# Attention steps in alternating order of array shapes, with routing and statistics moved

### Which function is being tuned?

```python
def layernorm(x): ...                     # over D, eps 1e-5
h = layernorm(x) * (1 + ca) + sa          # x: (4, 1024, 128) float32, sa .. gb from silu(c) @ wmod
q, k, v = (einsum('BSE,EHK->BSHK', h, w) for w in (w_q, w_k, w_v))      # 16 heads of 64
logits = einsum('BSHK,BMHK->BSHM', q, k) / sqrt(64)                      # causal mask
x = x + ga * einsum('BSHK,EHK->BSE', einsum('BSHM,BMHK->BSHK', softmax(logits + mask, axis=3), v), w_o)
h = layernorm(x) * (1 + cb) + sb
scores = softmax(h @ router_w.T + router_bias)                           # 32 experts
top, at = top_k(scores, 4); top = top / sum(top)
y = sum over the 4 chosen e of top_e * (silu(h @ gate_e.T) * (h @ up_e.T)) @ down_e.T
y = y + silu(h @ sgate.T) * (h @ sup.T) @ sdown.T                        # shared expert, hidden 512
out = x + gb * y
```

### What does the change do?

The even steps keep their order: transposed scores, plain scores, side work, times v. The odd steps take times v first, then side work, plain scores and transposed scores; the queues of ScalarE and VectorE are reordered to match. For query tiles with two plain-score units the diagonal one now comes first. The first half's root, logits and routing move from passes 18, 20 and 26, 27 to 18, 18 and 20, 25 (the router's weights are turned in pass 2), the scatters start two passes earlier at two per step, and `h` of the last batch goes to a spare tile. The second half's statistics move from a block of their own into the routing block, beside the experts' weights. In the experts' block the first rows are fetched ahead of the first two shared weights.

```diff
...
 UNITS = [(ch, kb) for ch in range(CH) for kb in range(CT * (ch + 1))]
 STEPS = len(UNITS)
 MAXIMA = [(t, 0, (t + 1) * P, True) for t in range(CT)] + [
-    m for t in range(CT, TILES) for m in ((t, 0, BANK, False), (t, BANK, (t + 1) * P - BANK, True))]
+    m for t in range(CT, TILES) for m in ((t, BANK, (t + 1) * P - BANK, True), (t, 0, BANK, False))]
 PROJECTIONS = ((KEYS, 0), (QUERIES, 0), (QUERIES, 1), (KEYS, 1))
 PROJECT_AT = (0, 1, 3, 4)
 MAX_TERMS = 1
@@ -42,7 +42,7 @@
 RING = 4
 M_AT, PV_AT = 2, 2
 
-STATS_PASS, ROOT_PASS, LOGIT_PASSES, ROUTE_PASS = 17, 18, (20, 26), 27
+ROUTER_PASS, STATS_PASS, ROOT_PASS, LOGIT_PASSES, ROUTE_PASS = 2, 17, 18, (18, 20), 25
 SCATTER_AT = (ROUTE_PASS + 2) * STEPS + 9
 
 PARTS = 2
@@ -118,7 +118,6 @@
...
-        layernorm_stats(nc, sem, "ln2", xs, mean[1], rstd[1], (slice(PT, PT + TILES), slice(PT + TILES, ALL)))
         h.append(sb("h2_second", [P, PT, D]))
         ht_hi, ht_lo = sb("h2t_hi", [P, B * S], F32R), sb("h2t_lo", [P, B * S], F32R)
         gate_up, down = sb("gate_up", [P, E, 2 * H]), sb("down", [P, E, D])
@@ -281,50 +280,6 @@
...
 
...
@@ -486,7 +441,7 @@
                             nc.gpsimd.affine_select(out=d, in_=d, compare_op=ALU.is_ge, fill=0.0, base=0,
                                                     pattern=[[0, 2], [1, P]], channel_multiplier=-1).then_inc(kept, 1)
                         if it * STEPS + u >= SCATTER_AT:
-                            scatter(2 if kb >= CT * ch else 3)
+                            scatter(2)
 
                 nc.gpsimd.memset(ident[:], 0.0).then_inc(const_steps, 1)
                 pool.wait_ge(const_steps, 1)
@@ -572,8 +527,8 @@
 
                     t, c0, n, diagonal = MAXIMA[m]
                     wait(max_done, it * STEPS + m - (it == 0 and 0 < m < STEPS - M_AT))
-                    if m in (0, CT, CT + 1):
-                        wait(hi_done if MAX_TERMS == 1 else qk_ready, it * 4 + {0: 2, CT: 3, CT + 1: 4}[m])
+                    if m in (0, CT):
+                        wait(hi_done if MAX_TERMS == 1 else qk_ready, it * 4 + {0: 2, CT: 4}[m])
                     width = max(n, 2 * P)
                     qs, ks = slice(t * P, (t + 1) * P), slice(c0, c0 + width)
                     terms = ((q_hi[:, par, qs], k_hi[:, par, ks]), (q_hi[:, par, qs], k_lo[:, par, ks]),
...
@@ -732,15 +687,33 @@
                     closing = r == PAIRS
                     filling = nxt and par == 1
                     v_base = b * (2 * PAIRS) + (r + 1) * 2
-                    for i in range(STEPS):
+
+                    def turned(i):
+
                         if cur:
                             scores_t(it, par, i)
-                        m = i - M_AT
-                        if m >= 0 and nxt:
-                            scores(it + 1, 1 - par, m)
-                        if m < 0 and cur:
-                            scores(it, par, STEPS + m)
-
+
+                    def for_maxima(i):
+
+                        if i >= M_AT and nxt:
+                            scores(it + 1, 1 - par, i - M_AT)
+                        if i < M_AT and cur:
+                            scores(it, par, STEPS + i - M_AT)
+
+                    def times_v(i):
+
+                        if i >= PV_AT and cur:
+                            values(it, p, i - PV_AT, b * (2 * PAIRS) + r // 2 * 4 + 4)
+                        if i < PV_AT and prv:
+                            values(it - 1, (r - 1) % PAIRS, STEPS + i - PV_AT)
+
+                    for i in range(STEPS):
+
+                        if i % 2 == 0:
+                            turned(i)
+                            for_maxima(i)
+                        else:
+                            times_v(i)
 
                         if i == 0 and nxt:
                             if par == 0:
@@ -751,12 +724,14 @@
                                 wait(x_done, b * CH + 2)
                             else:
                                 wait(shift_done, it * CH + 1)
-                            if it - 1 == ROOT_PASS:
+                            if it - 1 == ROUTER_PASS:
                                 wait(wot_copied, 3)
                             if it - 1 in LOGIT_PASSES:
                                 wait(part.logits_done, LOGIT_PASSES.index(it - 1) + 1)
                             if it - 2 == ROUTE_PASS:
                                 wait(placed_done, 1)
+                            if it - 4 == ROUTE_PASS:
+                                wait(part.steps, Part.PAIRED)
                             project(it + 1, (r + 1) % PAIRS, 0, ps_p[:])
                         if i == 1 and nxt:
                             wait(qk_ready, it * 4 + 5)
@@ -803,9 +778,9 @@
                             wait(shift_done, it * CH + 3)
                         if i == 10 and filling:
                             project_v((r + 1) % PAIRS, 0)
-                        if i == 10 and it in (ROOT_PASS, *LOGIT_PASSES, ROUTE_PASS + 1, ROUTE_PASS + 3):
+                        if i == 10 and it in (ROUTER_PASS, *LOGIT_PASSES, ROUTE_PASS + 1, ROUTE_PASS + 3):
                             wait(shift_done, it * CH + 3)
-                        if i == 10 and it == ROOT_PASS:
+                        if i == 10 and it == ROUTER_PASS:
                             wait(part.rw_in, 16)
                             tr(ps_p[:, 0:E], part.rw[:], ident[0:E, 0:E]).then_inc(wot_full, 1)
                         if i in (10, 11) and it in LOGIT_PASSES:
...
@@ -989,30 +964,19 @@
                     v_base = b * (2 * PAIRS) + (r + 1) * 2
                     buf = (r + 1) // 2 % 2
                     for i in range(STEPS):
-                        if cur:
+                        if i % 2 == 0 and cur:
                             exponentials(it, i)
-                        if it == 0 and 3 <= i < 3 + TILES:
-                            for b_sq in range(1, B):
-                                squares(b_sq, [t for t in range(TILES) if 3 + ((b_sq - 1) * TILES + t) // 3 == i])
-                        if it == 1 and i == 1:
-                            act.wait_ge(var_done, 2)
-                            nc.scalar.activation(var[:, TILES:ALL], var[:, TILES:ALL], ACT.Sqrt).then_inc(root_done, 1)
-                        if it == 0 and i in (6, 8):
-                            output_weights_out(i // 2 - 3)
-                        if it == STATS_PASS and i >= CT:
-                            squares2(i // TILES, range(i % CT * 2, i % CT * 2 + 2))
-                        if it == ROOT_PASS and i == 1:
-                            act.wait_ge(var_done, 3)
-                            nc.scalar.activation(var[:, 0:PT], var[:, 0:PT], ACT.Sqrt).then_inc(root_done, 1)
-                        if it == ROUTE_PASS and i == 8:
-                            part.exponentials(nc, act, weight)
+                        if i == PV_AT + CT - 1 and cur:
+                            raw_out(it, par, 0)
+                        if i == PV_AT - 1 and prv:
+                            raw_out(it - 1, 1 - par, 1)
                         if nxt and i in PROJECT_AT:
                             high_part(it + 1, 1 - par, PROJECT_AT.index(i))
                         if i == 2 and cur:
                             shift_out(it, 1)
                         if i == 9 and cur:
                             sum_out(it, 0)
-                        if it == ROOT_PASS and i == 10:
+                        if it == ROUTER_PASS and i == 10:
                             wait(wot_full, 3)
                             nc.scalar.copy(part.rwt[:], ps_p[:, 0:E]).then_inc(wot_copied, 1)
                         if it in LOGIT_PASSES and i >= 10:
@@ -1024,12 +988,25 @@
                             v_out(v_base, buf, (i - 10) * 2)
                         if i in (10, 11) and turn:
                             ht_high(b * CH + CH, i - 10, ps_p[:])
+                        if i % 2 == 1 and cur:
+                            exponentials(it, i)
+                        if it == 0 and 3 <= i < 3 + TILES:
+                            for b_sq in range(1, B):
+                                squares(b_sq, [t for t in range(TILES) if 3 + ((b_sq - 1) * TILES + t) // 3 == i])
+                        if it == 1 and i == 1:
+                            act.wait_ge(var_done, 2)
+                            nc.scalar.activation(var[:, TILES:ALL], var[:, TILES:ALL], ACT.Sqrt).then_inc(root_done, 1)
+                        if it == STATS_PASS and i >= CT:
+                            squares2(i // TILES, range(i % CT * 2, i % CT * 2 + 2))
+                        if it == ROOT_PASS and i == 1:
+                            act.wait_ge(var_done, 3)
+                            nc.scalar.activation(var[:, 0:PT], var[:, 0:PT], ACT.Sqrt).then_inc(root_done, 1)
+                        if it == ROUTE_PASS and i == 8:
+                            part.exponentials(nc, act, weight)
                         if i == 9 and nxt:
```

(101 more changed lines are left out.)

### What does the profiler show before the change?

One profiled execution on the slowest core, in us unless ns is written; L12 is line 12 of the kernel. 1 busy time (PEld: TensorE's weight loads), 2 busy tenths in 40 slices (PEclk: granted clock), 3 DMA queues, 4 the chain that ended last, 5 costly groups with the idle time before them and its releaser, 6 DMA issues. The chain is left out here.

```text
span 1621.4 us, 27400 instructions
## 1 busy us (share of the span) xinstructions
PE 1478.0 (91%) x9278; PEld 853.8 (53%) x9281; DVE 1179.8 (73%) x2223; ACT 695.0 (43%) x1207; POOL 375.3 (23%) x543
## 2 busy tenths in 40 slices
PE   5999999999999999999999999999986529999995
PEld 3454545455554545455554545444432419778783
DVE  7867787877777787877778776888753656555788
ACT  4654444444444444454444444444431524334221
POOL 1101000101010000001001010100585017557574
PEclk8999999999999999999999999999986669999998
DMA  9100000000000000000000000000011426667322
GB/s 355 72 1 2 2 2 2 2 2 2 2 1 2 1 2 1 2 2 2 2 2 2 2 2 2 2 2 2 28 43 37 125 86 184 176 164 191 107 54 81
DMA packets 111834, 70.79 MB, mean 44 GB/s; under 512 B 32672, under 2 KB 103904, under 8 KB 111712
## 3 DMA queue, kind: packets, MB, share of 16 engines
q1 hardware_dynamic: 103376, 51.98, 11.1%
q0 software_dynamic: 8192, 16.79, 3.7%
q10 hardware_dynamic: 144, 0.39, 0.1%
HBM read 32.70 MB, written 35.65 MB: 42 GB/s over the span
## 5 line engine op out<-in xcount | busy, mean ns | idle before, releaser
L1153 DVE TENSOR_REDUCE part_max<-ps_mx 128x2 f32<-128x256 f32 (+1 forms) x379 | 362.9, 958 | 190.0 <-PE ps_mx L587 119.5
L913 ACT ACTIVATE probs_t<-ps_st 128x1024 f32<-128x1024 f32 (+3 forms) x384 | 311.8, 812 | 419.4 <-PE ps_st L567 373.9
L486 POOL TENSOR_SCALAR_AFFINE_SELECT probs_t<-probs_t 128x256 f32<-128x256 f32 x256 | 113.6, 444 | 1037.3 <-ACT probs_t L913 1037.0
L612 PE MATMUL ps_o<-probs_t,v_two 128*64 128x512 f32 (+3 forms) x1536 | 335.5, 515 | 8.6 <-POOL probs_t L486 8.5
L1223 DVE TENSOR_TENSOR sums<-sums,probs_t 128x1024 f32<-128x1024 f32 (+3 forms) x256 | 218.3, 853 | 38.8 <-POOL probs_t L486 25.8
L567 PE MATMUL ps_st<-q_hi,k_hi 64*128 64x512 f32 (+2 forms) x768 | 174.8, 452 | 1.4 <-DVE part_max L1153 1.4
L567 PEld LDWEIGHTS ps_st<-q_hi,k_hi 64*128 64x128 f32 x768 | 72.0, 184 | 192.6 <-issue 158.8
L612 PEld LDWEIGHTS ps_o<-probs_t,v_two 128*64 128x64 f32 x1536 | 79.3, 136 | 153.2 <-issue 105.5
L583 PE MATMUL ps_mx<-k_hi,q_hi 64*128 64x256 f32 (+1 forms) x758 | 137.2, 358 | 16.7 <-DVE part_max L1153 13.0
L1659 POOL DMA_INDIRECT fetched<-sorted_y,slot x128 | 122.5, 957 | 71.8 <-issue 38.1
L567 PE MATMUL ps_st<-q_lo,k_hi 64*128 64x512 f32 (+2 forms) x768 | 134.4, 346 | 0.0
(11 more groups left out here) (308 smaller groups left out, 2396.9 us busy)
## 6 DMA issues: line engine op xcount, KB each, us to landing
sorted_h<-h_first SPq DMA_DIRECT2D x24, 512.0 KB, 6.3
rows<-sorted_h SPq DMA_DIRECT2D x48, 256.0 KB
sorted_y<-y_rows SPq DMA_DIRECT2D x48, 256.0 KB, 2.5
xs<-in_L_attn_x_BSE SPq DMA_DIRECT2D x4, 512.0 KB, 9.7
inv_row<-inv_parts SPq DMA_DIRECT2D x128, 4.0 KB
raw<-in_L_ffn_gate_w SPq DMA_DIRECT2D x8, 256.0 KB, 3.4
raw<-in_L_ffn_up_w SPq DMA_DIRECT2D x8, 256.0 KB, 3.7
raw<-in_L_ffn_down_w SPq DMA_DIRECT2D x8, 256.0 KB, 4.2
```

The lines of the kernel that those rows point to most:

```text
L486: nc.gpsimd.affine_select(out=d, in_=d, compare_op=ALU.is_ge, fill=0.0, base=0, pattern=[[0, 2], [1, P]], channel_multiplier=-1).then_inc( ...
L612: last = mm(ps_o[cols, off:BANK], v_two[:, p // 2 % 2, kb, p % 2, cols], probs_t[:, u % RING, hd, off:BANK], start=(kb == 0), stop=(kb == ...
L913: nc.scalar.activation(probs_t[:, u % RING, :, off:BANK], ps_st[:, u % 2, :, off:BANK], ACT.Exp).then_inc(exp_done, 1)
L1153: nc.vector.tensor_reduce(part_max[:, :, m], banks[:, :, 0:n], AX.X, ALU.max, negate=True).then_inc(max_done, 1)
```

### What were the times without the change?

| what | value |
|---|---|
| time, median of 3 | 1625.13 us (1623.23 to 1625.74) |
| profiled execution: its time, its span | 1623.1 us, 1621.4 us |
| busy over the span: PE, DVE, ACT, POOL | 1478.0, 1179.8, 695.0, 375.3 us |
| granted TensorE clock, mean of the span | 0.961 |
| PE busy in 200 to 400 us, and its clock | 195.47 us, 1.00 |
| PE busy in 1200 to 1240 us, and its clock | 29.96 us, 0.79 |
| POOL busy in 1200 to 1240 us | 32.61 us |
| first fetch of shared weights issued, first of the experts' rows | 1326.70, 1329.47 us |

### What happened to the run time?

The kernel now needs 1.4% more time.

The changed kernel takes 1647.6 us (median of 4, 1646.0 to 1648.32) against 1624.18 us before (median of 4); the ratio is 1.0143 (95% interval 1.0125 to 1.016). It is 23 us slower. The profiled execution took 1646.0 us, its span is 1644.3 us.

What follows compares the result with a forecast made beforehand. Attention, about 1,220 of 1,621 us, was taken as bound by TensorE. Reversal came out even (-31, +31), scatters -8, statistics -8, rows -2.8 us: 1625 - 19 = 1606 us, range 1582 to 1637; faster 0.70, same 0.09, slower 0.21.

Steps and rivals of the forecast that it cites:

- Array changes: Attention on TensorE: reversed odd steps save about ten shape changes a pass at 0.10 us, 1.0 us in 31 passes, -31 us.
- The new waits: Attention's reversed steps: shorter distances between dependent units add about 1.0 us of waits a pass, +31 us.
- projection 1 behind projection 0: Attention's reversed steps: only two short multiplications by v left between these projections, estimated 0.4 us of new wait.
- the spreading of the inverse behind projection 3: Attention's reversed steps: 0.4 us of new wait between the projection, there numbered 4, and the spreading of the inverse.
- some: Attention: unsized new wait behind the last maxima, whose reduction now follows the low part; within about 1.0 us a pass.
- The other way that the forecast named: Attention: new waits twice as long, TensorE having no slack; 31 us come back, 1637 us; slower was given 0.21.
- The last pass free of scatters: Attention's end: scatters starting two passes earlier free the last pass, where TensorE waits 8.5 us for GpSimd's masks; -8 us.
- The merged statistics: Second half's routing: one block puts expert weight loads 8 us earlier, and VectorE's chain waits for them; -8 us.
- Rows ahead of the shared weights: Experts' block: rows fetched ahead of six fetches of shared weights, 1326.70 to 1329.47 in the table; -2.8 us.

### Why was the prediction wrong?

The time went the other way, 23 us up where 19 us down were forecast, because of one part of the change: the reversed steps of attention, whose new waits on single-buffered banks cost 2.5 us a pass where 1.0 us was forecast. With the old step order put back and all else left changed, the kernel takes 1600.1 us instead of 1647.6, so the reversal costs 48 us, and the rest of the change gives 23 us.

- **Array changes cost 0.10 us each and become fewer: right in price, too high in number.** The forecast took about ten fewer in a pass of twelve steps, -1.0 us. The traces have 38.2 changes a pass before and 31.4 after, so 6.8 fewer and -0.7 us. The price came from one place, 0.33 us instead of 0.23 us to the next start; a second measurement bears it out: with steps 1 and 5 in the old order, a plain unit of two passes has 65 changes instead of 75 at equal waits, and takes 70.8 instead of 71.8 us. On a diagonal the maxima's mask has the shape of the side work, and in a reversed step it stands between the two 64-row operations and adds a change; the side work that ends steps 9 and 11 now falls between two scores of one shape. The Trainium skill, in TensorEngine Tiling (Array Packing), under Key Properties, has it that a change of tiling mode drains TensorE; the later start in the trace, 0.33 us instead of 0.23 us, fits that.
- **The new waits were forecast at 1.0 us a pass; they are 2.5 us. This step failed.** Over 24 passes TensorE's waits went from 24 to 83 us. With the 0.7 us of shape changes off, that is +1.8 us a pass where the forecast had 0, and the passes grew from 37.4 to 39.1 us. The forecast counted 0.4 us for projection 1 behind projection 0 (0.63 us measured, 15.1 us in 24 waits) and 0.4 us for the spreading of the inverse behind projection 3, which it calls 4 (0.75 us, 18.1 us in 24), and wrote "some" for the maxima. That "some" was the largest: the wait for the maxima's bank grew from 5.9 to 35.4 us, 1.2 us a pass more. Reversal brings the last maxima of a pass and the first of the next close together, two scores apart. VectorE has in between to make a low part (0.69 us) and to reduce (1.22 us), and it can't begin the low part before ScalarE's high part (0.60 us). Together that is 2.5 us behind the projection, and the next maxima waited 0.92 us for it. The three durations stand in a timeline of the kernel before.
- **The error is not in VectorE's order of work but in the distance.** With VectorE's reduction ahead of the low part the wait for the bank falls by 21.6 us and the wait for the turned maxima grows by 14.4 us, and the kernel takes 1642.1 us, 5.5 us less. With step 1 in the old order, the kernel takes 1615.7 us; with steps 1 and 5, 1600.7 us. Two of six reversed steps make the whole loss, 32 and 15 us. The other four come out even with the old order (1600.1 us): they win 0.5 us a pass in plain passes and lose 2.6 to 3.5 us around each change of batch.
- **The other way that the forecast named, waits twice as long and 1637 us, was the right one in kind**, and too cheap by 11 us: it doubled 1.0 us a pass where 2.5 came. Of its reason, the fixed order of ScalarE and VectorE, only VectorE's place for the reduction was tested, and that is worth 5.5 us.
- **The last pass free of scatters: right, and too small.** Forecast -8 us. From the last turned maxima to attention's end it takes 39.5 instead of 55.1 us, and 39.95 us with the old order put back, so it is not the reversal that does it. In that kernel the last turned maxima themselves come at 1198.2 instead of 1204.0 us; the last distance between two turnings fell from 17.8 to 9.9 us. The forecast counted the 8.5 us of mask waits but left out the clock, whose mean there rises from 0.69 to 0.83: TensorE's idle time in the stretch fell by 7.7 us and its busy time for the same 156 matmuls by 7.9 us. With the scatters late again the changed kernel takes 1675.4 us, 28 us more.
- **The merged statistics: forecast -8 us, measured 0.** From attention's end to the end of routing it takes 67.1 us before and after. The loads did start earlier, 1.2 us into the block instead of 9.1, but ScalarE takes the square root behind its copies of the first four experts' weights, which wait for those loads. Normalising starts 12.4 us into the block instead of 7.9, and the weights' stream then waits for TensorE. With the root ahead of the copies the stretch is 60.5 us and the kernel takes 1640.8 us, so most of the 8 us was there to be had. The diff showed this order; the forecast read only where the loads stood.
- **Rows ahead of the shared weights: right, as far as the traces show it.** The first rows are fetched 0.3 us after routing's end instead of 3.2 us, -2.9 us against the forecast -2.8 us; experts and output together take 290.5 instead of 295.1 us. No run had this part alone, and what the other 1.7 us are was not isolated.

### What carries over to other kernels?

When units of work on a saturated engine are reordered to save a small price per unit (here 0.10 us), list for each single-buffered bank the units that use it, and compare the new distance between neighbours with the time that the readers need, read off the timeline (here 0.60 + 0.69 us for a projection, and 1.22 us more for the maxima behind it). One step whose distance falls short by 0.6 us costs as much as six changes of shape give. Reverse only where the distance allows it, in the irregular passes too, and test steps one at a time: in this kernel two of six steps made the whole loss, and the gain of the other four was lost again around the changes of batch. In three of the runs a wait taken off one unit of work came back in part at another that waits for the same engine, so the price of an order is the sum over both.

### What did the runs show of the hardware that was not expected?

The granted clock seems to have a share in what a wait costs. From the last turned maxima to attention's end TensorE runs the same 156 matmuls in each kernel:

| kernel | stretch, us | waits for masks, us | idle, us | busy, us | mean clock |
|---|---|---|---|---|---|
| before | 55.14 | 8.5 | 16.4 | 38.77 | 0.69 |
| changed | 39.49 | 0.5 | 8.7 | 30.84 | 0.83 |
| changed, scatters late again | 58.50 | 13.7 | 21.6 | 36.94 | 0.69 |

Idle time is the stretch less the busy time. It follows the waits for masks: 8.0 us of waits fewer and 7.7 us less idle by the change, 13.2 us more waits and 12.9 us more idle with the scatters late again. The busy time moves as well, by 7.9 and 6.1 us, with the granted clock. The clock has two levels here, 1.00 and 0.50, and from the means TensorE had the lower one in about 34 of the 55 us before and 13 of the 39 us after (an estimate). Before the change it last falls to 0.50 around 1230 us, during the waits for masks, and stays there to the end of attention; in the changed kernel it stays at 1.00 until about 1273 us. In time, 8.0 us of waits for masks went with 15.6 us of the stretch, and 13.2 us of them with 19.0 us. That the waits lower the clock was not tested by itself.
